# Two-layer transformer on one core: second buffers and earlier loads in the delta rule, its preparation moved, values laid by column

## The chip, the cores and the metric

The kernel runs on one core of a Trainium2 chip. The metric is the device time of one execution in microseconds (us), the median of several. TensorE is called PE (its weight loads PEld), VectorE DVE, ScalarE ACT, GpSimd POOL, and SyncE SP; nearly all transfers are issued by SP on one queue.

## The reference

The input is x, 4 x 1024 tokens of 128 numbers in fp32. Layer 0 is an attention of 16 heads of 8 within each token (the 16 heads attend to each other) and a feed-forward part whose inputs and weights are rounded to FP4 in blocks of 16. Layer 1 is a gated delta rule over time and a mixture of 16 experts, of which each token takes the best four.

```python
qkv = jnp.einsum('bnm,fm->bnf', x, Wqkv).reshape(b, n, N_HEADS, -1)
q, k, v = (qkv[..., :dh], qkv[..., dh:2 * dh], qkv[..., 2 * dh:])
attn = jax.nn.softmax(jnp.einsum('bnhd,bngd->bnhg', q, k) / SCALE, axis=-1)
out = jnp.einsum('bnhg,bngd->bnhd', attn, v)
...
def step(S, xs):            # the delta rule, 1024 steps of time, 16 heads, state 64 x 64
    kt, vt, qt, at, bt = xs
    v_old = jnp.einsum('bhij,bhj->bhi', S, kt)
    upd = vt - at[..., None] * v_old
    dS = upd[..., :, None] * kt[..., None, :]
    S = jnp.clip(at[..., None, None] * S + bt[..., None, None] * dS, -5.0, 5.0)
    return (S, jnp.einsum('bhij,bhj->bhi', S, qt))
...
x = x + attn_0(layernorm(x)) + fp4_ffn(layernorm(x))
xn = layernorm(x)
x = x + delta_rule(xn) + experts(xn)
```

## The kernel before

**Layer 0 and the experts** are one loop of nine iterations, g = 0 to 8, each over a group of four tiles of 128 tokens. In iteration g the engines compute attention and feed-forward of group g, and beside them the experts of group g-1, which are independent of it. Iteration 0 has no experts, iteration 8 nothing but experts. The program of each engine is written out in a fixed order: on PE and ACT the pieces of attention (turning `hid`, `xn` and `attn`, the projection to q, k and v) stand at fixed places between the experts (PE_PIECES, ACT_PIECES, the loop over `e`). On DVE `scores` multiplies q and k of all pairs of heads (L630) and sums (L633), `values` multiplies the softmax with v (L643) and sums (L645), `quantize` rounds to FP4 in nine parts (L244 to L255), `x_new` (L740) adds the results, `router_logits` and `router_combine` pick the experts. The tile `qkv` holds q, k and v of a head next to each other, 24 floats a head. L480 and L499 are the two matmuls of an expert, L339 and L355 ACT's work on their results, L280 POOL's sum; L421 is PE's transpose of whatever tile, L494 the last matmul of the experts' row.

**The preparation of the delta rule** follows the last expert. SP loads five weights, PE turns them in 40 transposes (L1514), ACT copies them out in ten copies (L1389), SP stores them again. The gates of all tokens go through exp and log (ACT L1373, L1375), a sum over time by a matmul with a triangle (L1502), a reciprocal (DVE L1779), transposes (L1498, L1506) and 24 stores. All engines wait until every store has landed (`PREP`).

**Layer 1** goes over c, eight pairs of heads, and in each over s, eight chunks of 128 tokens. One step is written once for each engine (`sync_step`, `tensor_step` and so on), and `run` calls it in eight filling steps, a loop of seven c of eight "main" steps, eight "last", eight "drain" and one more. A step works on several chunks: it projects, convolves and normalizes k and q of a chunk eight ahead (`n + AHEAD`), forms its matrix `lower` and stores it to lower_d; it projects v two chunks ahead; it completes the inverse of a chunk one ahead from the inverses of its 32-wide diagonal blocks; and it multiplies its own chunk with the state. PE's order in a step is half_products (L1564), u_products (L1575, L1578), the projection of k and q, output and state (L1601 to L1618), corner_products, projection of v, keys turned, gate projection, full_products, key products, full corner (L1726), output projection, w_product, values turned.

The inverses of the diagonal blocks of four chunks at a time are made by POOL in `invert_blocks` (L1240, L1244, L1246), in two pieces in the steps with s % 4 equal to 0 and 1, after ACT has turned them (L1458). In the step with s % 4 = 2 the result is stored to dinv_d, turned by ACT (L1431) and stored again; then the chunk's own parts are loaded, as in each other step: `corner` (two loads, L1115) and `inv_t` (four loads, L1118), with `lower_b` (L1107) ahead of them. Once in each c, at s = 0, `check_clip` (L1285) has POOL read a value that says whether the clip of the state could have acted.

On SP a step's loads stand in one queue. The load of `lower_b` has a wait ahead of it (L1105) for `s_inv[1]`, which PE signals when full_products has read the one buffer that there is.

## Time and profile before

| | us |
|---|---|
| median of 3 runs | 2717.61 |
| lowest, highest | 2715.39, 2721.03 |
| profiled execution, its own time | 2731.69 |
| its span in the trace | 2730.1 |
| busy: PE, DVE, ACT, POOL | 2070.8, 1840.7, 1524.6, 1067.1 |
| mean granted clock of TensorE | 0.852 |

All times of the trace are counted from the start of the span. The loop of layer 0 runs to 911, with a period of 102.4; the preparation to 970; the filling steps of layer 1 to 1116.3; its main steps to 2532.4. A row of the windows gives the stretch and its length, then the busy time of PE, PEld, DVE, ACT and POOL with the number of instructions in brackets, the granted clock of TensorE as a share of full speed, the share of time in which the DMA engines are busy, and GB/s. A row in order of time gives start, duration, engine, line, operation and tiles, and in square brackets the idle time ahead of it with what ended it. A matmul row may stand for many (x16), and its duration is then that of all.

### The profile page before, as it was taken

To read this page: it belongs to the slowest core of one execution; us is meant where nothing else is said; L and a number is where in the kernel's file an instruction comes from. 1 tells how busy PE (TensorE), PEld (TensorE's weight loads), DVE (VectorE), ACT (ScalarE), POOL (GpSimd) and SP (SyncE) were. 2 spreads that over 40 slices of the span, in tenths; PEclk is the share of its full clock that TensorE was granted. 3 is DMA by queue.
4 is the path that set the end of the run, shared out by engine and by line. 5 is a ranking of instruction groups with operands and counts; after the bars stand their busy time and mean duration, and the time that the engine had idled before them with its cause. 6 is when DMAs were issued, how large, how long until landed. Compare 5 with 4: busy or idle time off the path is not lost.

```text
span 2730.1 us, 56904 instructions
## 1 busy us (share of the span) xinstructions
PE 2070.8 (76%) x19734; PEld 1665.5 (61%) x19734; DVE 1840.7 (67%) x2822; ACT 1524.6 (56%) x3059; POOL 1067.1 (39%) x1408
## 2 busy tenths in 40 slices
PE   3387777777779445788888888888878888888786
PEld 1255555555556333677777777767667677767675
DVE  6897897897891144666767667667757667667432
ACT  2166466466465445666676566566566566566320
POOL 0033433433442205345445535535535534525510
PEclk9799899899898755798999788889888888888876
DMA  3000000000000344667676666666766776676543
GB/s 106 0 1 1 1 1 1 1 1 1 1 1 1 88 121 112 156 173 173 167 185 171 156 163 164 158 166 170 155 164 167 157 168 167 151 166 159 129 109 98
DMA packets 663850, 288.68 MB, mean 106 GB/s; under 512 B 220528, under 2 KB 648512, under 8 KB 663488
## 3 DMA queue, kind: packets, MB, share of 16 engines
q1 hardware_dynamic: 663488, 284.33, 42.6%
q8 instruction: 169, 2.77, 0.5%
q14 instruction: 193, 1.58, 0.2%
HBM read 141.66 MB, written 142.65 MB: 104 GB/s over the span
## 4 chain that ended last, share of the span: by engine, by line
PE 29%; DVE 26%; issue 13%; POOL 11%; ACT 8%; DMA 7%; SPq 6%; POOLq 1%; DVEq 0%; ACTq 0%
DVE prod L643 6%; DMA corner<-dinv_d 5%; POOL blocks_x L1246 5%; POOL block_prod L1244 4%; PE psum L1578 3%; PE psum L1528 3%; DVE attn L645 3%; PE psum L499 3%; SPq L1115 2%; PE psum L480 2%; PE psum L1575 2%; PE psum L471 2%; PE psum L1705 1%; PE psum L1604 1%; PE psum L1601 1%
## 5 line engine op out<-in xcount | busy, mean ns | idle before, releaser
L280 POOL TENSOR_TENSOR moe_sum<-moe_sum,weighted 128x512 f32<-128x512 f32 x128 | 263.5, 2058 | 486.4 <-ACT weighted L355 484.1
L499 PEld LDWEIGHTS psum<-w_all,hidden 128*128 128x128 f32 x2048 | 251.3, 194 | 76.1 <-issue 75.4
L480 PE MATMUL psum<-xn2T,w_all 128*128 128x512 f32 x512 | 264.1, 630 | 37.4 <-ACT hidden L339 37.4
L1246 POOL TENSOR_TENSOR blocks_x<-blocks_x,block_prod 128x30 f32<-128x30 f32 (+14 forms) x480 | 248.4, 518 | 44.6 <-issue 5.5
L499 PE MATMUL psum<-w_all,hidden 128*128 128x128 f32 x2048 | 252.5, 277 | 15.4 <-ACT hidden L339 15.4
L1244 POOL TENSOR_TENSOR block_prod<-blocks_l,blocks_x 128x30 f32<-128x30 f32 (+14 forms) x480 | 225.3, 469 | 36.4
L1264 POOL TENSOR_TENSOR rhs<-k_tok,neg_gamma 128x512 f32<-128x512 f32 x64 | 67.7, 1057 | 424.6 <-PE psum L1578 424.2
L339 ACT ACTIVATE hidden<-psum,b_t 128x512 f32<-128x512 f32 x256 | 172.9, 690 | 65.8 <-PE psum L480 64.9
L355 ACT ACTIVATE weighted<-psum,combine 128x128 f32<-128x128 f32 x480 | 136.5, 368 | 102.9 <-PE psum L499 102.9
L1474 ACT ACTIVATE decay<-decay,bias_s 128x128 f32<-128x128 f32 x512 | 156.5, 388 | 36.3 <-DVE bias_s L1920 36.3
L1528 PE MATMUL psum<-xn2T,w_kq 128*128 128x262 f32 x448 | 148.9, 489 | 33.9 <-DVE pmat L1963 33.9
L643 DVE TENSOR_TENSOR prod<-score,qkv 128x2048 f32<-128x2048 f32 x32 | 173.9, 5435 | 0.0
L1836 DVE SCALAR_TENSOR_TENSOR k_cols<-psum,conv_kq,k_cols 128x512 f32<-128x512 f32 x192 | 143.4, 747 | 31.6 <-ACT k_cols L1409 28.1
L1578 PE MATMUL psum<-rhs,inv_t 128*128 128x64 f32 x1024 | 164.0, 330 | 0.0
L1578 PEld LDWEIGHTS psum<-rhs,inv_t 128*128 128x128 f32 x1024 | 163.3, 250 | 0.0
L480 PEld LDWEIGHTS psum<-xn2T,w_all 128*128 128x128 f32 x512 | 94.2, 203 | 112.4 <-issue 52.5
L1256 POOL TENSOR_SCALAR_AFFINE_SELECT decay<-decay 128x1024 f32<-128x1024 f32 x64 | 69.9, 1092 | 227.6 <-DMA decay<-g_d 148.8
L1836 DVE SCALAR_TENSOR_TENSOR v_cols<-psum,conv_vg,v_cols 128x512 f32<-128x512 f32 x192 | 143.0, 745 | 23.1 <-ACT v_cols L1437 20.9
L1404 ACT ACTIVATE u_tok<-psum 128x512 f32<-128x512 f32 x64 | 38.2, 597 | 199.3 <-PE psum L1578 199.3
L1827 DVE TENSOR_REDUCE u_bound<-u_tok 128x64 f32<-128x512 f32 x64 | 43.8, 684 | 154.7 <-ACT u_tok L1404 151.6
L1836 DVE SCALAR_TENSOR_TENSOR q_cols<-psum,conv_kq,q_cols 128x512 f32<-128x512 f32 x192 | 142.9, 744 | 6.3 <-ACT q_cols L1414 4.2
L1528 PEld LDWEIGHTS psum<-xn2T,w_kq 128*128 128x128 f32 x448 | 104.2, 244 | 55.0 <-DVE pmat L1963 35.7
(261 smaller groups left out, 5122.6 us busy)
## 6 DMA issues: line engine op xcount, KB each, us to landing
decay<-g_d SPq DMA_DIRECT2D x65, 512.0 KB, 9.6
lower_d<-lower SPq DMA_DIRECT2D x64, 512.0 KB, 4.0
lower_b<-lower_d SPq DMA_DIRECT2D x64, 512.0 KB, 7.2
y_in<-y_d SPq DMA_DIRECT2D x65, 256.0 KB, 3.6
q_cols_d<-q_cols SPq DMA_DIRECT2D x64, 256.0 KB, 2.6
k_rows_d<-k_tok SPq DMA_DIRECT2D x64, 256.0 KB, 3.3
gamma<-gamma_d SPq DMA_DIRECT2D x128, 128.0 KB, 6.4
v_gate_d<-gate SPq DMA_DIRECT2D x64, 256.0 KB, 2.5
```

What stands on the lines that cost most here:

```text
L280: g_.tensor_tensor(moe_sum[:], moe_sum[:], weighted[:, n % 2], ALU.add).then_inc(s_acc, 1)
L339: a.activation(hidden[:, e % 3, k, :], H1_BANKS[u % 3][:, :], ACT.Gelu, bias=b1_t[:, u:u + 1]).then_inc(s_hg, 1)
L355: last = a.activation(dst[:, i, :], src[:, i * P:(i + 1) * P], ACT.Copy, scale=combine[:, m % 2, i, e:e + 1])
L480: t_.matmul(H1_BANKS[u % 3][:, :], w1_all[:, e, k * P:(k + 1) * P], xn2T[:, m * GTOK:(m + 1) * GTOK], start=True, stop=True).then_inc(s_h1, 1)
L499: last = t_.matmul(bank[:, i * P:(i + 1) * P], hidden[:, e % 3, k, i * P:(i + 1) * P], w2_all[:, e * HT + k, :], start=(k == 0), stop=(k = ...
L643: link(v.tensor_tensor(prod[:, i % 2, :].rearrange("p (h d g) -> p h d g", h=HEADS0, d=DH0), p.to_broadcast(wide), x_v.to_broadcast(wide), ...
L1244: then(g.tensor_tensor(prod, blocks_l[:, j, j + 1:BL][:, :, None].to_broadcast([P, m, j]), blocks_x[:, j, 0:j][:, None, :].to_broadcast([P ...
L1246: then(g.tensor_tensor(blocks_x[:, j + 1:BL, 0:j], blocks_x[:, j + 1:BL, 0:j], prod, ALU.subtract))
L1474: last = x.activation(decay[:, s % 2, i, :], decay[:, s % 2, i, :], ACT.Exp, bias=bias_s[:, i:i + 1])
L1528: last = t_.matmul(extended(bank_pair)[:, 2 * j:2 * j + 2, :], w, x_s[:, 2 * j:2 * j + 2, s * P - HALO:(s + 1) * P], start=True, stop=True)
L1578: last = t_.matmul(P7[:, col(HP * b + h, DH)], inv_t[:, sl, h * B + b, :], rhs[:, sl, h, b, 0, :], start=False, stop=(b == B - 1 and h == ...
L1836: v.scalar_tensor_tensor(out=dst, in0=extended(bank_pair)[:, :, k:k + P], scalar=at, in1=dst, op0=ALU.mult, op1=ALU.add).then_inc(chain if ...
```

## The change

1. The columns of the projection in layer 0 are permuted when its weights are copied: all q, then all k, then v with the heads innermost, so that L643 (after: L675) reads neighbouring floats where it read every 24th. The order of DVE's work in the loop is changed with it: the FP4 rounding of the next group is done whole ahead of x_new, the first scores' product of the next group stands behind it, and two tiles' scores come ahead of `router_logits`, the third ahead of `router_combine`.
2. The weights of the delta rule are loaded, turned and stored in iteration 0 of layer 0 (in tiles that are idle then), its gates prepared in iteration 8 between the experts.
3. `lower_b` and `corner` get two buffers each. Their loads and that of `inv_t` move to the head of SP's step, behind waits for half_products (`s_nt`) and for u_products (`s_u`). In steps with s % 4 = 2 the corner is still loaded behind the store of the inverse, now without waiting for the turned one. The last row of blocks is loaded at the head of the step s % 4 = 0 instead of the end of the one before.
4. In a step, ACT turns the blocks right behind the silu of k, and loads silu's table at the step's start; PE projects the gate ahead of turning the keys; DVE's taps of q come one place earlier. Tiles are placed otherwise in SBUF, so that the preparation's results find room beside layer 0.

```diff
-                x_v = qkv[:, g % 2, i, :].rearrange("p (g c) -> p c g", c=3 * DH0)[:, 2 * DH0:3 * DH0, :][:, None, :, :]
+                x_v = qkv[:, g % 2, i, 2 * D:3 * D].rearrange("p (d g) -> p d g", d=DH0)[:, None, :, :]
...
                 for e in range(SUMS):
+                    if g == 0 and e < 10:
+                        turn_weights(pe, e)
+                    if not l0 and e == 2:
+                        sum_gates(pe)
+                    if not l0 and e == 3:
+                        turn_sums(pe)
+                    if not l0 and e == 8:
+                        turn_gates(pe)
...
                 if nxt:
-                    quantize_xn(g + 1, (0, 6))
+                    quantize_xn(g + 1, (0, 9))
                 if l0:
                     dve.wait_ge(s_out0, g + 1)
                     dve.wait_ge(s_xplus, g + 1)
...
-        corner = sb1("corner", [P, NI, 2 * BL])
+        corner = sb1("corner", [P, 2, NI, 2 * BL])
...
+            if z.vg_on:
+                sp.wait_ge(s_nt, nth(b1))
+                sp.wait_ge(s_st_low, nth(m, 16))
+                waited(sp)
+                sp.dma_start(lower_b[:, z.sm % 2], lower_rows(z.cm, z.sm)).then_inc(s_ld_lower, 16)
+                if s % 4 != 2:
+                    load_corners(sp, z)
+                    load_inverses(sp, z)
...
-            if z.vg_on:
-                sp.wait_ge(s_inv[1], nth(b1))
-                sp.wait_ge(s_st_low, nth(m, 16))
+                sp.wait_ge(s_st_x, 16 * (z.group + 2))
                 waited(sp)
-                sp.dma_start(lower_b[:], lower_rows(z.cm, z.sm)).then_inc(s_ld_lower, 16)
-            if z.sub_on and s % 4 == 2:
-                sp.wait_ge(s_st_x, 32 * (z.group + 2))
-            if z.vg_on:
...
+                load_corners(sp, z)
...
+        def load_inverses(sp, z):
+            mine = slice((z.sm % 4) * QB * NI, (z.sm % 4 + 1) * QB * NI)
+            if z.out_on:
+                sp.wait_ge(s_u, nth(z.n))
+                waited(sp)
...
+            if z.kq_on:
+                x.preload_act_table_set("silu_and_others")
...
             if z.kq_on:
                 act.wait_ge(s_tapk, nth(a))
                 x.activation(k_cols[:], k_cols[:], ACT.Silu).then_inc(s_silk, 1)
+            if z.sub_on and s % 4 == 0:
+                act.wait_ge(s_ld_blocks, (z.group + 1) * 32)
+                x.activation(blocks_x[:], blocks_l[:].rearrange("p j i -> p i j"), ACT.Copy, scale=-1.0).then_inc(s_turn, 1)
```

DVE in the loop of layer 0, from the end of one group's moments to the router of the next, before:

```order
L601 TENSOR_SCALAR scale<-scale 128x4
L253 SCALAR_TENSOR_TENSOR qy<-qy,qm 128x512
L254 TENSOR_TENSOR qy<-qy,qm 128x512
L255 TENSOR_TENSOR xq<-qy,qs 128x512
L604 RECIPROCAL scale<-scale 128x4
L605 TENSOR_TENSOR xn<-xn,scale 128x512
L630 TENSOR_TENSOR prod<-qkv 128x2048
L633 TENSOR_REDUCE score<-prod 128x256
L653 TENSOR_TENSOR logits<-psum,rb_bc 128x64
L654 TENSOR_TENSOR gates<-psum,rb_bc 128x128
L656 TENSOR_REDUCE row_max<-logits 128x4
L657 TENSOR_TENSOR logits<-logits,row_max 128x64
```

The same place after:

```order
L632 TENSOR_SCALAR scale<-scale 128x4
L661 TENSOR_TENSOR prod<-qkv 128x2048
L635 RECIPROCAL scale<-scale 128x4
L636 TENSOR_TENSOR xn<-xn,scale 128x512
L665 TENSOR_REDUCE score<-prod 128x256
L661 TENSOR_TENSOR prod<-qkv 128x2048
L665 TENSOR_REDUCE score<-prod 128x256
L685 TENSOR_TENSOR logits<-psum,rb_bc 128x64
L686 TENSOR_TENSOR gates<-psum,rb_bc 128x128
L688 TENSOR_REDUCE row_max<-logits 128x4
L689 TENSOR_TENSOR logits<-logits,row_max 128x64
L661 TENSOR_TENSOR prod<-qkv 128x2048
```

The three last parts of the rounding have gone ahead of x_new, and the first product of the scores stands where they stood; a second product and its sum come ahead of the router's logits.

SP in a main step with s % 4 = 1, 3 or 0, without its semaphore rows, before:

```order
L1073 DMA decay<-g_d 128x8x128
L1091 DMA y_d<-y_out 512x1x128
L1096 DMA gamma<-gamma_d 64x4x128
L1107 DMA lower_b<-lower_d 128x8x128
L1115 DMA corner<-dinv_d 32x8x32
L1115 DMA corner<-dinv_d 64x8x32
L1118 DMA inv_t<-dinv_d 32x8x32
L1124 DMA v_gate_d<-gate 128x4x128
L1130 DMA q_cols_d<-q_cols 512x1x128
```

After:

```order
L1115 DMA decay<-g_d 128x8x128
L1133 DMA lower_b<-lower_d 128x8x128
L1222 DMA corner<-dinv_d 32x8x32
L1222 DMA corner<-dinv_d 64x8x32
L1231 DMA inv_t<-dinv_d 32x8x32
L1145 DMA y_d<-y_out 512x1x128
L1150 DMA gamma<-gamma_d 64x4x128
L1164 DMA v_gate_d<-gate 128x4x128
L1170 DMA q_cols_d<-q_cols 512x1x128
```

The loads of `lower_b`, `corner` and `inv_t` (whose three further rows of the same kind are left out) have gone from behind y_d and gamma to right behind the load of decay.

ACT in iteration 8 of layer 0, at the first experts, before:

```order
L394 ACTIVATE xn2T<-psum 128x512
L339 ACTIVATE hidden<-psum,b_t 128x512 x3
L403 ACT_TABLE_LOAD
L403 ACTIVATE logits<-logits 128x64
L339 ACT_TABLE_LOAD
L339 ACTIVATE hidden<-psum,b_t 128x512 x2
L355 ACTIVATE moe_sum<-psum,combine 128x128 x4
```

After:

```order
L409 ACTIVATE xn2T<-psum 128x512
L352 ACTIVATE hidden<-psum,b_t 128x512 x3
L417 ACT_TABLE_LOAD
L420 ACTIVATE logits<-logits 128x64
L1442 ACTIVATE gates<-gates 128x1024
L1444 ACTIVATE lower_b<-gates 128x1024
L352 ACT_TABLE_LOAD
L352 ACTIVATE hidden<-psum,b_t 128x512 x2
L368 ACTIVATE moe_sum<-psum,combine 128x128 x4
```

The exp (`gates`) and the log (into `lower_b`) of the gates stand between the router's exp and the second expert's hidden; before, they came behind the last expert.

## Rows read from the trace of the kernel before

**Rows 1.** The page, part 4: shares of the chain that ended last.

```profile
PE 29%; DVE 26%; issue 13%; POOL 11%; ACT 8%; DMA 7%; SPq 6%; POOLq 1%; DVEq 0%; ACTq 0%
```

**Rows 2.** Windows: stretch, length, busy PE, PEld, DVE, ACT, POOL, clock, DMA share, GB/s.

```profile
206.00:308.40 102.40, 77.72 (x424) 55.66 (x424) 87.66 (x80) 61.70 (x131) 40.40 (x20) 0.92 0.00 1
...
829.00:911.00 82.00, 74.99 (x425) 54.92 (x423) 9.66 (x31) 54.37 (x127) 30.54 (x24) 0.94 0.00 1
911.00:970.00 59.00, 12.68 (x59) 10.57 (x60) 11.28 (x8) 12.78 (x19) 2.94 (x6) 0.56 0.62 153
...
1116.30:2532.40 1416.10, 1184.54 (x14175) 1008.23 (x14176) 971.51 (x1887) 886.83 (x1736) 662.35 (x1084) 0.87 0.68 165
```

**Rows 3.** Groups of DVE's instructions by form, 206 to 309 us.

```profile
L643 DVE TENSOR_TENSOR prod<-score,qkv 128x2048 f32<-128x2048 f32 x5 | 27.2, 5438 | 0.0
L630 DVE TENSOR_TENSOR prod<-qkv 128x2048 f32<-128x2048 f32 x4 | 9.5, 2387 | 0.0
...
L633 DVE TENSOR_REDUCE score<-prod 128x256 f32<-128x2048 f32 x4 | 9.1, 2286 | 0.1
```

**Rows 4.** Instructions in order of time, PE and DVE, 206 to 309 us.

```profile
212.61 1.12 PE L421 MATMUL psum<-ident,attn 128*128 128x128 f32 x4 [9.63 <-DVE attn L731]
219.98 0.69 DVE L740 TENSOR_TENSOR x_new<-x_plus,psum 128x512 f32<-128x512 f32 x1 [4.57 <-PE psum L510]
272.31 1.12 PE L480 MATMUL psum<-xn2T,w_all 128*128 128x512 f32 x2 [2.75 <-ACT hidden L339]
280.67 0.90 PE L421 MATMUL psum<-ident,hid 128*128 128x128 f32 x3 [5.46 <-DVE hid L255]
281.37 3.21 PE L480 MATMUL psum<-xn2T,w_all 128*128 128x512 f32 x4
288.53 1.88 PE L480 MATMUL psum<-xn2T,w_all 128*128 128x512 f32 x4
```

**Rows 5.** Instructions in order of time, 905 to 975 us, three engines.

```profile
905.72 1.15 PE L494 MATMUL psum<-b_rows,combine_t 16*128 16x128 f32 x8
917.02 6.55 DVE L1779 RECIPROCAL gates<-gates 128x1024 f32<-128x1024 f32 x1 [1.68 <-ACT lower_b L1375]
923.63 1.97 PE L1498 MATMUL psum<-ident,gates 128*128 128x128 f32 x8 [16.76 <-DVE gates L1779]
970.01 0.78 ACT L1409 ACTIVATE k_cols<-psum,conv_kq 128x512 f32<-128x512 f32 x1 [33.43 <-PE psum L1526]
```

**Rows 6.** Waits, 1116 to 2532 us: total, times, longest.

```profile
PE psum L1564 <- DMA corner<-dinv_d: 81.3, 31, 5.5
```

**Rows 7.** PE in order of time: starts of half_products in five steps.

```profile
1388.79 0.69 PE L1564 MATMUL psum<-corner,lower_b 32*32 32x32 f32 x32
1408.94 0.69 PE L1564 MATMUL psum<-corner,lower_b 32*32 32x32 f32 x32
1815.24 1.06 PE L1564 MATMUL psum<-corner,lower_b 32*32 32x32 f32 x32 [4.84 <-DMA corner<-dinv_d]
1842.24 0.69 PE L1564 MATMUL psum<-corner,lower_b 32*32 32x32 f32 x32
1995.03 0.69 PE L1564 MATMUL psum<-corner,lower_b 32*32 32x32 f32 x32
```

**Rows 8.** POOL and ACT in order of time, around two inversions.

```profile
1835.21 0.15 POOL L1240 MEMSET blocks_x<- 128x32 f32 x1 [5.83 <-ACT blocks_x L1458]
1874.68 1.09 POOL L1256 TENSOR_SCALAR_AFFINE_SELECT decay<-decay 128x1024 f32<-128x1024 f32 x1 [0.47 <-POOL blocks_x L1246]
1931.21 0.18 POOL L1285 TENSOR_TENSOR flag<-within,no 1x1 int32<-1x1 int32 x1
1940.64 0.16 POOL L1240 MEMSET blocks_x<- 128x32 f32 x1 [9.25 <-issue]
1980.65 1.97 ACT L1431 ACTIVATE blocks_l<-blocks_x 128x1024 f32<-128x1024 f32 x1 [3.39 <-POOLq L1249]
```

**Rows 9.** The page, part 6: DMA issues, count, KB each, us to landing.

```profile
lower_b<-lower_d SPq DMA_DIRECT2D x64, 512.0 KB, 7.2
```

More of the change, by code:

```diff
@@ new lines, in sum_gates, with turn_sums, turn_gates @@
+        def sum_gates(pe):
+            pe.wait_ge(s_const, 5)
+            pe.wait_ge(s_prep_a, 2)
+            nc.tensor.matmul(BANK_A[:, :], tri[:], log_ab[:, :, 0:H1], start=True, stop=True).then_inc(s_prep_t, 1)
+        def turn_sums(pe):
+            pe.wait_ge(s_prep_v, 3)
+            for j in range(4):
+                last = nc.tensor.transpose(BANK_B[:, col(j)], neg_g[:, j, :], ident[:])
+            last.then_inc(s_prep_t, 1)
+        def turn_gates(pe):
+            pe.wait_ge(s_prep_v, 5)
+            pe.wait_ge(s_prep_a, 5)
+            for m, bank in enumerate((BANK_A, BANK_B)):
```

285 lines of the change are left out of this document (159 added, 126 removed).

## The prediction

> **What bounds the kernel now.** I read the page first: one core, and a chain that ended last of which no engine holds more than 29% [rows 1]. So no engine is the bound of the whole, and the span has to be cut into stages. The windows do that [rows 2]. A group of layer 0 repeats every 102.40 us; DVE is busy 87.66 of it and PE 77.72. The delta rule's preparation (911 to 970) has PE busy 12.68 of 59.00. The loop of layer 1 takes 1416.10 us for 56 steps, 25.3 a step and 202.3 for each c; there no engine is near full (PE 1184.54, DVE 971.51, ACT 886.83, POOL 662.35), DMA engines are at 0.68. The first is a stage with two engines near their limit, the second is latency, the third is a ring of waits.
>
> In layer 0 the forms of DVE show where its time lies [rows 3]: the product of the values, L643, takes 5.438 us for 128x2048, and the product of the scores, L630, 2.387 for as many elements. Both multiply fp32 from SBUF; L630 reads 8 neighbours at a time, L643 reads a value every 24 floats. The order of time shows who waits [rows 4]: PE waits 5.46 us for hid (from L255) and then runs four L480 in 3.21 where others take 1.88, so it comes out of the wait at half clock; DVE in turn waits 4.57 for the output product. The two engines wait for each other once in each group.
>
> In layer 1 each step starts with half_products, L1564, which waits 81.3 us in all, in 31 steps, for the corner that is loaded from dinv_d [rows 6]. The starts of L1564 give the length of steps [rows 7]: 1388.79 to 1408.94 is 20.15 with no wait; 1815.24 to 1842.24 is 27.00, after a wait of 4.84. After that wait L1564 itself takes 1.06 for what takes 0.69 at full clock, and so do the matmuls behind it for some 8 us, which I put at 3.9 more: the wait costs twice.
>
> **The change, part by part.**
>
> *Values by column.* Four L643 a group. With the values of one column side by side, its nearest row is L630: 2.39. So DVE gets back 4 x (5.44 - 2.39) = 12.2 us of its 87.66 in a group. That alone isn't the gain, since PE has 77.72 of work and its own waits. I replay the group with the new order on DVE: quantize of the next group stands whole ahead of x_new, the scores' product of the next group is in front of its moments, two score tiles come ahead of the router. What remains in front of hid is shorter by the products moved away from there, some 4.5 us (one L630 and one sum, 2.39 + 2.29, from the same view). PE then resumes at about 276.2 instead of 280.67, loses 1.3 us less at half clock (3.21 against 1.88) and arrives at the transposes of attn (212.61 + 102.4 = 315.0) at 299.6; attn, 12.2 + 4.5 earlier, is ready at 297.4. So PE no longer waits there and the half clock behind that wait goes too, 1.2. The period becomes 102.4 - (315.0 - 299.6) - 1.2 = 85.8, that is 16.6 less, and PE is the bound. Seven such groups give 116, the first group, which has no experts beside it and hence gains the products alone, 12.6: **129 us**. Upper bound of the gain: DVE's idle too gone, 20 a group, 150. Lower bound: if L643 stays at 5.44, only the reordering, some 5 a group, 35.
>
> The Trainium skill, "VectorE: DVE Perf Modes", section "Mode 1× (REGULAR) — the baseline", says that an fp32 operand with an odd stride works in this mode as any other; its table gives 2293 ns for 2048 fp32 elements. L630 agrees with that (2387), L643 doesn't (5438) [rows 3]. By the rule the stride can't be the reason and nothing would be gained from another layout.
>
> *Preparation moved.* From the end of the last expert's row, L494 ending at 906.9, to the first k_cols at 970.01 are 63 us [rows 5]; of these the load and projection that any order needs take about 4, so 58.9 go. The weights' part (40 transposes, ten copies, 7 MB of traffic) goes to g=0, where no expert runs; it must be stored before ACT copies xn2T at g=1, which comes some 100 us later, against 59 us that the whole needed in its old place: cover enough. What moves to g=8 isn't free, because PE is the bound of the experts: it is busy 74.99 of 82.00 in that stage [rows 2]. In line there: the exp and log of the gates on ACT, 1024 elements each, 2.9 by the 0.78 that ACT takes for 512 [rows 5]; the sum's matmul 1.0, half of the four L480 of 1.88 [rows 4]; twelve transposes 1.85, where eight take 1.97 at half clock [rows 5]; exp and copy of the sums with two table loads, for which PE waits some 2.5, as in layer 0 where such an insertion makes it wait 2.75 [rows 4]: 8.3 us. **58.9 - 8.3 = 50.6**. The reciprocal (6.55 us [rows 5]) and its two copies lie on DVE, which is busy only 9.66 us there [rows 2]. If all of it were hidden, 59; if the stores of the gates (24 issues, after PE's last transposes) end behind the experts, some 15 come back, 36.
>
> *Corner and lower doubled, loads at the head.* Before, the load of lower_b waits for full_products of the same step, and on SP the corner and the inverses stand behind it; lower_b needs 7.2 us from issue to landing [rows 9], and L1564 of the next step waits for them. Now they wait only for L1564 (the corner) and for L1578 of the same step (the inverses, some 4 us in), and have some 15 us to land. Behind SP's new waits stand y_d, gamma, the gate and q; they are issued some 6 us later than the head, and are wanted only late in the step or in the next one. So the wait of L1564 goes in steps where the corner exists already: those with s not 2 modulo 4.
> What is late next? The clean step of 20.15 [rows 7] shows the floor: DVE from one lower to the next, which needs 20.2. And the inversion of the blocks on POOL, once in four steps. Take the second half of a c (s=4 to 7): POOL starts the chain at 1835.21 and ends it just ahead of 1874.68, 39.0 us [rows 8]. Before, it waits for ACT's turn, 20 us into the step (1815.24 to 1835.21). Now the turn stands behind the silu of k and the chain can start at 12.5, when POOL is through with gamma_q; it ends at 51.5, which is 10 us into s=6, where ACT is about to reach it. So this half goes by its steps: 21.3 (the first has 1.98 of work for the corner's product in it), 20.3, 20.9, and 22.8 for s=7 with the bound's scan: 85.3. First half (s=0 to 3): POOL has the clip check ahead of the chain, 1931.21 to 1940.64, 9.4 us in this c [rows 8], 5.5 in the shortest of the seven. So 12.5 + 5.5 to 9.4 + 39.0 = 57 to 61, and from the end of the chain to s=3 are 14.4 (from 1980.65, when ACT turns its result, to 1995.03 [rows 7, 8]), because store, turn, store and two loads follow each other: 71 to 75, and 20.3 for s=3. The c becomes 177 to 180; I take 179. **7 x (202.3 - 179) = 163 us**.
> Bounds: at the floor of 20.2 everywhere except at the check, 171 (219 in all); with no better steps than the fastest c of before, 190.5, only 83.
> The filling steps and the last ones have the same ring but fewer of the loads; I take 8 and 12, **20 us**, between 0 and 35.
>
> *The small ones.* The silu table's load on ACT (1.28) ahead of its need, the gate projection in front of keys_turned and DVE's order of the taps are inside the 20.2 to 21.3 already, at nothing apart; if they help they move the floor, which is the third rival.
>
> **Sum.** 129 + 51 + 163 + 20 = 363. The profiled execution took 2731.7 us, so 2368.7 in a profile. The median of the three runs is 2717.6, 14.1 less; in the same proportion the time is about **2355 us**.
>
> **The rivals.**
> 1. *Layer 1 doesn't get to its floor* (0.22). DMA is at 0.68; the same bytes in 179 us for each c make 0.77, now with 1.25 MB asked for at one moment at a step's head; Longer landings, or late loads of decay on POOL, would leave the c at 190.5, the fastest of before. Then 7 x 11.5 = 80 more: 2435.
> 2. *L643 stays as it is* (0.12), because the broadcast of score and not the stride costs it. Layer 0 gains 35 instead of 129: 2449. For it: the product's form has four dimensions where L630 has fewer. Against it: both broadcast both ways, only the step differs. This is also what the skill's rule would give.
> 3. *Steps below the forecast* (0.12): the clip's value is ready when POOL asks for it, and the gate projection fills PE so that the clock stays high. A c of 171: 2300.
> 4. *Slower than before* (0.02). SP is one queue: with the head's loads waiting for L1578, the stores behind them (y_d, gate, q) are late, then the next step's decay, and POOL waits for it. SP issues some 18 transfers a step, about 14 us with gaps by my estimate. It decides once this queue needs over 28.5 us a step: 25.3 as before and the 180 us of layer 0 and preparation spread over 56 steps. At 28.7 the time would be 2730.
>
> **How the numbers follow.** 0.52 for the forecast, with its own range 2320 to 2395 (layer 0 between 105 and 140, layer 1 between 140 and 185). With rivals 1 and 3 and half of 2 the range is 2298 to 2448. A measurement here tells 0.2% (5 us) apart. Faster 0.97, within 0.01, slower 0.02.
>
> **What would show it.** L643 near 2.4 us; period of layer 0 near 86 with PE waiting for hid less than 2; k_cols of the first step some 10 us behind the last L494; L1564 no longer waiting for the corner except at s=3, and steps of 20 to 23; POOL's chain starting 12 us into s=4 and about 20 into s=0. The prediction is wrong if the period of layer 0 stays over 92, or if steps of layer 1 get a new wait, for inv_t, decay or lower_b, above 2 us.

## The result, and the profile after

The changed kernel takes 2546.3 us, the median of four runs, against 2719.3 for the kernel before on the same chip: a ratio of 0.9364 with an interval of 0.9347 to 0.938. It is faster by 173 us; 2355 had been forecast and the range ended at 2448. The profile says where the missing 191 us are. Layer 0 and the preparation gave nearly what was forecast. The main steps of layer 1, from which 163 us were expected, gave nothing. In the traces 184 us are saved (2730.1 to 2545.9) of the 363 that the prediction sums up. The other 12 or so lie in its last step: it took 14 us off because the profiled execution before was that much above the median, and the one after is only 1.1 above its own (2547.4 against 2546.3).

The windows of the kernel after, for one group of layer 0, for the last row of experts and for the main steps of layer 1 (columns as in [rows 2]):

```profile
185.60:271.20 85.60, 76.08 (x427) 55.23 (x426) 77.98 (x80) 61.25 (x131) 29.04 (x19) 0.98 0.00 1
...
708.00:792.00 84.00, 77.02 (x430) 56.58 (x428) 20.22 (x41) 57.81 (x128) 25.90 (x21) 0.94 0.11 22
...
942.39:2362.22 1419.83, 1132.06 (x14176) 979.21 (x14175) 964.73 (x1888) 876.89 (x1737) 663.49 (x1084) 0.88 0.68 165
```

Layer 0's period has fallen from 102.40 to 85.60, PE is busy for 76.08 us of it and its granted clock is at 0.98 (0.94 in the group behind it). The main steps take 1419.83 us where they took 1416.10, with the same DMA share of 0.68: 202.8 us for each c against 202.3.

The groups of DVE's work by form, 200 to 300 us, answer to [rows 3]; the two rows of x_new under them are from the view of one line (first and last start), after and before:

```profile
L675 DVE TENSOR_TENSOR prod<-score,qkv 128x2048 f32<-128x2048 f32 x4 | 9.3, 2331 | 0.0
```

```profile
L781 DVE TENSOR_TENSOR x_new<-x_plus,psum x8: 686/686/689, 109.0 to 708.0; 128x512 f32<-128x512 f32 x8
```

```profile
L740 DVE TENSOR_TENSOR x_new<-x_plus,psum x8: 686/689/690, 122.1 to 829.1; 128x512 f32<-128x512 f32 x8
```

The product of the values takes 2.33 us instead of 5.44 (2.39 in the mean of 24 from 186 to 700 us). The last x_new stands at 708.0 instead of 829.1, 121.1 earlier.

PE and ACT in order of time at the end of the experts, the answer to [rows 5]:

```profile
792.12 1.15 PE L517 MATMUL psum<-b_rows,combine_t 16*128 16x128 f32 x8
```

```profile
798.78 0.78 ACT L1473 ACTIVATE k_cols<-psum,conv_kq 128x512 f32<-128x512 f32 x1
```

From the start of the experts' last matmul to the first k_cols are 6.7 us where 64.3 were. That is 57.6 us less. The experts' part between the last x_new and this matmul has grown from 76.6 to 84.1, 7.5 us, for the gates' work in it. So k_cols starts at 798.8 instead of 970.0: 171.2 us are saved there (121.1 + 57.6 - 7.5), and all of them are left at the end.

Layer 1. The waits from 942 to 2362 us (total, times, longest), to be held against [rows 6]:

```profile
POOL blocks_x L1298 <- ACT blocks_x L1495: 130.5, 14, 12.9
PE psum L1799 <- ACT full_prod L1526: 121.1, 25, 12.2
ACT blocks_x L1495 <- DMA blocks_l<-lower_d: 119.4, 14, 11.9
...
PE psum L1637 <- DMA corner<-dinv_d: 36.4, 11, 5.0
```

The wait for the corner has gone from 81.3 to 36.4 us. But ACT has a wait that it never had: in each of the 14 steps with s % 4 = 0 it stands at the turn of the blocks (L1495), 8.5 us in the mean, until their last row has come. ACT's own rows in order of time show what stands behind it:

```profile
1656.49 0.61 ACT L1492 ACTIVATE k_cols<-k_cols 128x512 f32<-128x512 f32 x1
1668.37 1.94 ACT L1495 ACTIVATE blocks_x<-blocks_l 128x1024 f32<-128x1024 f32 x1 [11.26 <-DMA blocks_l<-lower_d]
1670.21 0.77 ACT L1504 ACTIVATE v_cols<-psum,conv_vg 128x512 f32<-128x512 f32 x1
1670.87 0.59 ACT L1509 ACTIVATE k_square<-psum 128x512 f32<-128x512 f32 x1
```

and SP's rows in the same step show why the row is late:

```profile
1657.12 0.49 SPq L1115 DMA_DIRECT2D decay<-g_d  x1
1658.08 0.37 SPq L1237 DMA_DIRECT2D blocks_l<-lower_d  x1
1658.78 2.79 SPq L1133 DMA_DIRECT2D lower_b<-lower_d  x1
1661.75 6.03 SPq L1222 DMA_DIRECT2D corner<-dinv_d  x2
1668.04 2.43 SPq L1231 DMA_DIRECT2D inv_t<-dinv_d  x4
```

The step began on PE at 1646.70. The head of SP's step is 10.4 us behind that, for SP still has the stores of the step before to issue (in the mean of the seven c the load of decay is issued 11.6 us into s = 0, 8.9 into s = 4 and 4.7 to 7.3 into the others); the row of blocks is asked for at 1658.1, right behind 512 KB of decay, and ACT is ready for it at 1657.1. The two loads of the corner then need 6.03 us merely to be issued.

DMA issues in the main steps of the kernel after (KB each, median us to landing):

```profile
lower_b<-lower_d SPq DMA_DIRECT2D x56, 512.0 KB, 10.7
...
dinv_d<-blocks_x SPq DMA_DIRECT2D x14, 512.0 KB, 11.7
...
blocks_l<-lower_d SPq DMA_DIRECT2D x14, 128.0 KB, 9.2
corner<-dinv_d SPq DMA_DIRECT2D x56, 32.0 KB, 8.1
```

and of the kernel before, the same view, 1116 to 2532 us:

```profile
lower_b<-lower_d SPq DMA_DIRECT2D x56, 512.0 KB, 7.5
...
dinv_d<-blocks_x SPq DMA_DIRECT2D x14, 512.0 KB, 7.3
...
blocks_l<-lower_d SPq DMA_DIRECT2D x14, 128.0 KB, 2.8
corner<-dinv_d SPq DMA_DIRECT2D x56, 32.0 KB, 5.3
```

All four now land later after their issue. The bytes are the same, but they are asked for together; the experiments 8 and 9 below show that for the corner. The starts of L1637 give the mean length of a step by its s, seven each (s = 0 to 7), worked out from the trace:

| kernel | s=0 | 1 | 2 | 3 | 4 | 5 | 6 | 7 | c |
|---|---|---|---|---|---|---|---|---|---|
| before | 29.1 | 22.8 | 26.8 | 23.7 | 26.4 | 22.0 | 27.4 | 24.1 | 202.3 |
| after | 34.6 | 19.8 | 24.3 | 23.0 | 32.8 | 19.9 | 24.6 | 23.7 | 202.8 |

Six of eight steps became shorter, by 11.5 us together, and the 11.9 us that s = 0 and s = 4 grew took all of it back.

### The profile page after: what moved, and what is told of

It reads as the page before. It is cut to its first block, busy times and chain, and to the rows that moved or that the text cites. A ratio compares the mean times of both kernels' runs of the same rounds, so it can differ in the third digit from the quotient of the medians.

```text
span 2545.9 us, 57027 instructions
## 1 busy us (share of the span) xinstructions
PE 1997.6 (78%) x19734; PEld 1623.4 (64%) x19734; DVE 1752.5 (69%) x2824; ACT 1510.2 (59%) x3058; POOL 995.1 (39%) x1409
## 4 chain that ended last, share of the span: by engine, by line
PE 25%; SPq 19%; DMA 15%; issue 14%; DVE 11%; POOL 10%; ACT 7%; POOLq 1%; ACTq 0%; DVEq 0%
PE psum L522 6%; DMA dinv_d<-blocks_x 6%; PE psum L503 5%; DMA blocks_l<-lower_d 5%; SPq L1222 5%; POOL blocks_x L1304 4%; POOL block_prod L1302 4%; SPq L1231 3%; DMA lower_d<-lower 3%; PE psum L494 2%; SPq L1191 2%; SPq L1150 1%; PE psum L1778 1%; PE psum L444 1%; PE psum L1601 1%
## 5 line engine op out<-in xcount | busy, mean ns | idle before, releaser
L287 POOL TENSOR_TENSOR moe_sum<-moe_sum,weighted 128x512 f32<-128x512 f32 x128 | 192.5, 1504 | 459.5 <-ACT weighted L368 457.1
L522 PEld LDWEIGHTS psum<-w_all,hidden 128*128 128x128 f32 x2048 | 258.4, 199 | 74.5 <-issue 72.8
L503 PE MATMUL psum<-xn2T,w_all 128*128 128x512 f32 x512 | 253.8, 607 | 41.5 <-ACT hidden L352 41.5
L522 PE MATMUL psum<-w_all,hidden 128*128 128x128 f32 x2048 | 260.9, 283 | 15.4 <-ACT hidden L352 15.4
L1302 POOL TENSOR_TENSOR block_prod<-blocks_l,blocks_x 128x30 f32<-128x30 f32 (+14 forms) x480 | 225.8, 470 | 36.4
L1799 PE MATMUL psum<-inv_t,full_prod 64*64 64x64 f32 x1024 | 88.1, 249 | 132.9 <-ACT full_prod L1526 132.3
L1799 PEld LDWEIGHTS psum<-inv_t,full_prod 64*64 64x64 f32 x1024 | 79.5, 161 | 142.3 <-SPq L1056 129.0
L1601 PE MATMUL psum<-xn2T,w_kq 128*128 128x262 f32 x448 | 139.5, 465 | 34.2 <-DVE pmat L2046 34.0
L1651 PE MATMUL psum<-rhs,inv_t 128*128 128x64 f32 x1024 | 149.8, 311 | 0.0
L1651 PEld LDWEIGHTS psum<-rhs,inv_t 128*128 128x128 f32 x1024 | 148.8, 231 | 0.0
L1762 PE MATMUL psum<-corner,lower_b 64*64 64x64 f32 x1024 | 72.2, 221 | 76.6 <-DVE inv_t L2082 69.0
```

Of the source, the lines that this page charges most:

```text
L287: g_.tensor_tensor(moe_sum[:], moe_sum[:], weighted[:, n % 2], ALU.add).then_inc(s_acc, 1)
L503: t_.matmul(H1_BANKS[u % 3][:, :], w1_all[:, e, k * P:(k + 1) * P], xn2T[:, m * GTOK:(m + 1) * GTOK], start=True, stop=True).then_inc(s_h1, 1)
L522: last = t_.matmul(bank[:, i * P:(i + 1) * P], hidden[:, e % 3, k, i * P:(i + 1) * P], w2_all[:, e * HT + k, :], start=(k == 0), stop=(k = ...
L1302: then(g.tensor_tensor(prod, blocks_l[:, j, j + 1:BL][:, :, None].to_broadcast([P, m, j]), blocks_x[:, j, 0:j][:, None, :].to_broadcast([P ...
L1601: last = t_.matmul(extended(bank_pair)[:, 2 * j:2 * j + 2, :], w, x_s[:, 2 * j:2 * j + 2, s * P - HALO:(s + 1) * P], start=True, stop=True)
L1651: last = t_.matmul(P7[:, col(HP * b + h, DH)], inv_t[:, sl, h * B + b, :], rhs[:, sl, h, b, 0, :], start=False, stop=(b == B - 1 and h == ...
```

## The experiments

The kernels were timed in five groups, each on one chip with the kernel before beside it: its medians are 2719.3, 2720.8, 2731.4, 2709.5 and 2717.4 us. So kernels of different groups are compared by their ratio to it, and a difference of ratios is turned into us with 2719. "Row" is the load of the last row of blocks. All but the last two keep the changed kernel's layer 0 and preparation as they are. The theory at first was that the late row alone holds the steps; the rival, that the transfers do, whatever their order.

**1. The row alone put back.**

```diff
-            if z.sub_on and s % 4 == 0:
-                sp.wait_ge(s_st_low, nth(a - 1, 16))
-                waited(sp)
-                load_blocks(sp, lower_d[c, NS - 1:NS] if s == 0 else lower_d[c + 1, s - 1:s], 3)
...
+                if s % 4 == 3:
+                    sp.wait_ge(s_st_low, nth(a, 16))
+                    waited(sp)
+                    load_blocks(sp, lower_d[c + 1, s:s + 1], 3)
```

> The changed kernel with one load put back: the last row of blocks is loaded at the end of the step s % 4 = 3, ahead of the next load of decay, as before the change. Theory (the load of 128 KB, issued behind decay's 512 KB and just ahead of lower's 512 KB, lands 9 us later, and ACT stands at the turn until then): the wait of ACT for blocks (97.6 us in 12 steps) goes, the steps s % 4 = 0 fall from 34 to 21 to 24 us, and the time falls by 130 to 170, to some 2380 to 2415. Rival (the DMA engines or SP's queue hold these steps in any order): the wait only changes its name, for corner or decay, and the time stays within 30 us of 2546.

Measured: 2494.0 us, ratio 0.9148 (0.9122 to 0.9173). That is 0.0216 below the changed kernel, some 59 us, not 130 to 170. Its steps are 25.4, 23.7, 26.9, 20.7, 28.2, 20.6, 26.7, 24.9, a c of 197.1 (40 us less in the seven c; the rest of the 59 is outside them or between executions). Waits and issues of its main steps:

```profile
PE psum L1637 <- DMA corner<-dinv_d: 55.5, 21, 7.3
...
ACT blocks_x L1495 <- DMA blocks_l<-lower_d: 41.7, 10, 8.1
```

```profile
blocks_l<-lower_d SPq DMA_DIRECT2D x14, 128.0 KB, 2.8
corner<-dinv_d SPq DMA_DIRECT2D x56, 32.0 KB, 9.6
```

The row lands in 2.8 us again and ACT's wait falls from 119.4 to 41.7, s = 0 from 34.6 to 25.4. But part of the wait comes back under the corner's name, whose landing is now 9.6. Nearly all that is left of ACT's wait is in s = 4, where SP comes to ask for the row only 13 to 15 us into the step in five of seven c. The late row was one cause and not the only one; of the two theories each had a part.

**2. The turn alone put back** (ACT L1495 behind the silu of q; the row stays late).

```diff
-            if z.sub_on and s % 4 == 0:
-                act.wait_ge(s_ld_blocks, (z.group + 1) * 32)
-                x.activation(blocks_x[:], blocks_l[:].rearrange("p j i -> p i j"), ACT.Copy, scale=-1.0).then_inc(s_turn, 1)
...
                 x.activation(q_cols[:, s], q_cols[:, s], ACT.Silu).then_inc(s_silq, 1)
+            if z.sub_on and s % 4 == 0:
+                act.wait_ge(s_ld_blocks, (z.group + 1) * 32)
+                x.activation(blocks_x[:], blocks_l[:].rearrange("p j i -> p i j"), ACT.Copy, scale=-1.0).then_inc(s_turn, 1)
```

> The changed kernel with ACT's turn of the blocks put back behind the silu of q; the load stays at the head of s % 4 = 0. Theory (late load): the turn is reached some 5 us later, and v_cols, k_square, gate and k_tok are no longer behind it; the wait is 4 to 6 us instead of 9, some 5 us less in each of 16 steps: 2450 to 2490. Rival (the early turn alone is at fault, the load is in time for the old place): the wait goes whole, 2400 or less.

Measured: 2524.7, ratio 0.926 (0.9232 to 0.9287), 28 us less than the changed kernel, where 56 to 96 had been expected. The wait itself is as the theory said, 4.9 us in the mean where it was 8.5:

```profile
ACT blocks_x L1522 <- DMA blocks_l<-lower_d: 68.6, 14, 10.3
```

So the row is too late for the old place of the turn as well; the load's move is at fault, and while the row is late the turn's move makes it worse.

**3. Both put back** (the two diffs together).

> Both put back: load of the last row at the end of s % 4 = 3, turn behind the silu of q. Theory (late load): no wait at the turn, the chain on POOL starts some 6 us later than in the run with the load alone put back, which costs where POOL's chain bounds, in the first half of a c: 0 to 8 us for each c, 2390 to 2450. Rival (the early turn is the fault): the same as with the turn alone put back.

Measured: 2506.7, ratio 0.9196 (0.9173 to 0.9219), 13 us above the first kernel: with the row in time, the early turn is worth something, as the theory had it. The time itself is above the expected 2390 to 2450, as the first kernel's was above its own range.

**4. The loads of lower_b, corner and inv_t late** (row early; both buffers stay double).

```diff
-                sp.wait_ge(s_nt, nth(b1))
...
+            if z.vg_on and s % 4 != 2:
+                sp.wait_ge(s_inv[1], nth(b1))
+                sp.wait_ge(s_st_low, nth(m, 16))
+                waited(sp)
+                sp.dma_start(lower_b[:, z.sm % 2], lower_rows(z.cm, z.sm)).then_inc(s_ld_lower, 16)
+                load_corners(sp, z)
+                load_inverses(sp, z)
```

> The first of these kernels (last row loaded early), with the loads of lower_b, corner and inv_t at their old place on SP behind gamma and with the old wait for full_products; both buffers stay double. It prices the early loads alone. Theory (early loads are worth the wait of L1564 and the half clock behind it, some 5 us in three of four steps): 100 to 170 slower than the kernel with the last row early, 2500 to 2560. Rival (with the last row in time the loads at the head earn little): within 40 us of it.

Measured: 2525.8, ratio 0.9255 (0.9216 to 0.9293), 32 us slower than the first kernel; the rival was right. Here the corner lands as fast as before the change, and is waited for 91.7 us:

```profile
corner<-dinv_d SPq DMA_DIRECT2D x56, 32.0 KB, 5.4
```

```profile
PE psum L1640 <- DMA corner<-dinv_d: 91.7, 39, 6.0
```

So the early loads with the row in time gain 32 us, where all of layer 1's main steps were to give 163: asked for earlier, the corner also takes 4.2 us longer. SP's issue time, summed instruction by instruction over the main steps, says the same: the corner's two loads take 146 us of SP before the change, 151 here, 244 after the change and 244 in the first kernel. The c is 200.4 here, as in the old program (202.3, and 200.0 in the sixteenth kernel): without the early loads the other edits to layer 1, the early turn among them, give nothing that these traces can tell.

**5. Fewer bytes.** Four stores of 256 KB in each step (q, k, v, gate) are read only if the state's clip has acted. Here they are cut to 16 of 128 partitions, on the first kernel.

```diff
-                sp.dma_start(q_cols_d.rearrange("c p b (s t) -> c s p b t", t=P)[c + 2, s], q_cols[:, s]).then_inc(s_st_q, 16)
+                sp.dma_start(q_cols_d.rearrange("c p b (s t) -> c s p b t", t=P)[c + 2, s][0:16], q_cols[0:16, s]).then_inc(s_st_q, 16)
```

> The kernel with the last row early, and the four 256 KB stores of q, k, v and gate that only the branch for a clipped state reads are cut to 16 of 128 partitions: as many issues on SP, 0.9 MB fewer in each step (of some 3.5). The copies that the clip's branch would need are left out; it isn't taken. Theory A (transfers stand behind each other: bytes asked for at once make the corner, the inverse's store and the blocks land late): landings shorten and a c falls from 197 to 180 to 188, so 60 to 120 us less, 2375 to 2435. Theory B (SP's issues are the bound, by their number): under 25 us less. Theory C (POOL's inversion with the clip check bounds a c): under 25 us less.

Measured: 2459.6, ratio 0.9005 (0.8981 to 0.9029), 0.0143 below the first kernel, 39 us; a c of 191.1. The DMA share falls from 0.69 to 0.59, and the inverse's store lands in 6.2 us instead of 9.3. The saving is less than theory A's 60, more than B and C allow.

**6. Fewer issues as well**: the same stores and the one of the norms are left out, SP increments their semaphores instead.

```diff
-                sp.dma_start(q_cols_d.rearrange("c p b (s t) -> c s p b t", t=P)[c + 2, s], q_cols[:, s]).then_inc(s_st_q, 16)
+                sp.sem_inc(s_st_q, 16)
```

> The same four stores and the small one of the norms left out altogether: five issues fewer in each step, some 4 us of SP's time. Theory A: like the run with small stores, within 30 us. Theory B: 100 us or more below the kernel with the last row early, and 60 or more below the one with small stores. Theory C: within 25 us of 2494.

Measured: 2404.3, ratio 0.8795 (0.8768 to 0.8822), 96 us below the first kernel and 55 below the fifth, with as many GB/s as there (136). Steps of 23.4, 23.4, 26.0, 20.6, 23.8, 19.8, 23.4, 23.0: a c of 183.4. Its main steps:

```profile
corner<-dinv_d SPq DMA_DIRECT2D x56, 32.0 KB, 9.4
```

```profile
ACT blocks_x L1492 <- DMA blocks_l<-lower_d: 13.4, 6, 2.6
PE psum L1634 <- DMA corner<-dinv_d: 7.0, 7, 2.6
```

The corner still takes 9.4 us to land, and is hardly waited for: SP comes to its head sooner (decay is issued 5.7 us into the step in the mean of all, 8.9 in the first kernel, 7.8 in the fifth). With 39 us for the bytes and 55 for the stores' place on SP both theories have a part; C, POOL's inversion as what holds the first kernel, is out. The 55 us aren't SP's issuing alone: a store left out takes with it the wait ahead of it for its data, and the last eighth of the bytes. The eighth kernel shows how little issuing alone may be worth.

**7. The inverse's store first** (in s % 4 = 2 ahead of decay and lower_b, on the first kernel).

```diff
+            if z.sub_on and s % 4 == 2:
+                sp.wait_ge(s_subx, z.group + 1)
+                waited(sp)
+                sp.dma_start(dinv_d[0, z.group], blocks_x[:]).then_inc(s_st_x, 16)
             if z.kq_on:
                 sp.wait_ge(s_pm, nth(a - 1, 2))
```

> The kernel with the last row early, and in the step s % 4 = 2 the store of the inverse (dinv_d from blocks_x) stands ahead of the loads of decay and lower_b instead of behind them. Theory A: the store lands in some 6 us instead of 9 to 13, the corner of that step with it, s % 4 = 2 falls from 26.8 by 3 to 5 us: 14 x 4 = 55 us less, some 2440. Theory C, or the finding that SP now waits for POOL at its head: no change or up to 30 slower.

Measured: 2528.9, ratio 0.9252 (0.9227 to 0.9278), 28 us slower than the first kernel. The step s = 2 grew from 26.9 to 31.5: in the first half of a c POOL isn't ready when SP comes to its head, and all that SP has to issue stands behind that wait (decay is issued 14.8 us into s = 2 instead of 7.5). A place in SP's queue is only good as long as its data are there.

**8. Decay behind the corner** (on the first kernel: the load of decay moved behind the loads of lower_b, corner and inv_t).

```diff
-            if z.kq_on:
-                sp.wait_ge(s_pm, nth(a - 1, 2))
-                waited(sp)
-                load_decay(sp, c + 1 + (s + 1) // NS, (s + 1) % NS)
             if z.sub_on and s % 4 == 2:
                 sp.wait_ge(s_subx, z.group + 1)
                 waited(sp)
                 sp.dma_start(dinv_d[0, z.group], blocks_x[:]).then_inc(s_st_x, 16)
+            if z.kq_on:
+                sp.wait_ge(s_pm, nth(a - 1, 2))
+                waited(sp)
+                load_decay(sp, c + 1 + (s + 1) // NS, (s + 1) % NS)
```

> The kernel with the last row early, and the load of decay (512 KB) stands behind the loads of lower_b, corner and inv_t at the head of SP's step. Theory A: the corner lands some 3 us earlier after its issue, its wait in L1637 (46 us in all) goes, but decay comes some 6 us later and POOL waits for it where it has no slack: 20 to 50 less. Theory B or C: within 15 us.

Measured: 2503.3, ratio 0.9164 (0.9133 to 0.9194): the same as the first kernel within both intervals. That isn't because the order doesn't matter. The waits of its main steps:

```profile
POOL decay L1314 <- DMA decay<-g_d: 175.2, 27, 11.4
PE psum L1637 <- DMA corner<-dinv_d: 27.8, 10, 6.0
```

Without decay ahead of it the corner lands in 4.2 us instead of 9.6, and PE's wait for it is halved (27.8 for 55.5). But decay is issued 12.6 us into the step in the mean instead of 8.9, and POOL waits 175.2 us for it where it waited 81.2: one wait has taken the other's place. SP has also lost issue time, 891 us in all in the main steps for 1050 (the corner's loads 86 for 244), and the c is 196.1 for 197.1. So less issue time on SP didn't by itself shorten the steps.

**9 to 11. Another queue.** The load of decay issued by ACT behind silu's table (9), the five stores issued by ACT at the end of its step (10), both (11).

```diff
             if z.kq_on:
                 x.preload_act_table_set("silu_and_others")
+                act.wait_ge(s_pm, nth(a - 1, 2))
+                waited(act)
+                load_decay(act, c + 1 + (s + 1) // NS, (s + 1) % NS)
```

> The kernel with the last row early, and the load of decay is issued by ACT instead of SP, at the start of ACT's step (another queue). All bytes stay. Theory A and B together (SP's issues stretch, and land late, because they stand behind 512 KB of decay in one queue): the issue of the corner gets shorter than 4.4 us a step, its landing shorter than 9.6, a c falls from 197 to 185 to 192: 2410 to 2460 on the clock of the earlier runs. Rival D (the 16 DMA engines themselves are what is full, whatever queue asks): within 20 us of 2494.

> The kernel with the last row early, and the five stores of q, k, v, gate and norms are issued by ACT at the end of its step instead of by SP. All bytes stay and ACT has some 2.8 us more in each step. Theory B (SP's time in each step): of the 94 us that leaving them out gives, 40 to 70 come here: 2425 to 2455. Rival D: within 20 us of 2494. If ACT's added time is on the path: slower than 2494.

> Both moves together: decay and the five stores on ACT. If SP's queue bounds the step, both gains add to 80 to 120: 2375 to 2415, a c near 183. If ACT becomes the bound: no better than the better of the two.

Measured: 0.9209 (0.918 to 0.9237), 0.9169 (0.9135 to 0.9202) and 0.9298 (0.9269 to 0.9328) of the kernel before, where the first kernel has 0.9148. None gained. With decay on ACT's queue the corner's issue on SP falls from 244 to 133 us, its landing from 9.6 to 4.6, and PE waits 12.9 us for it instead of 55.5. But the store of lower now lands in 6.2 us instead of 4.1, and the row, which can only be asked for behind that store, is waited for longer, 59.0 us instead of 41.7. The row itself still lands in 2.8:

```profile
lower_d<-lower SPq DMA_DIRECT2D x56, 512.0 KB, 6.2
...
corner<-dinv_d SPq DMA_DIRECT2D x56, 32.0 KB, 4.6
```

```profile
ACT blocks_x L1495 <- DMA blocks_l<-lower_d: 59.0, 8, 9.3
...
PE psum L1637 <- DMA corner<-dinv_d: 12.9, 6, 3.4
```

With the stores on ACT, ACT has the issues on its path (half_prod waits 36.4 us for the norms' store in 1150 us). The twelfth kernel parts the queue from the bytes.

**12. No stores for the clip, and decay on ACT's queue.**

> The five stores for the clip's branch left out, and decay's load issued by ACT, the row early. It takes away bytes, SP's issues and the queue ahead of the corner together. If the steps that the prediction gave (177 to 180 a c) are right once the transfers are out of the way: a c of 176 to 182, 2360 to 2400. If something else (POOL's inversion, ACT) holds the c at 183: the same as with the stores left out alone, 2390 to 2410.

Measured: 2438.9, ratio 0.8982 (0.8944 to 0.902), 51 us *slower* than the sixth, a c of 188.8. The row lands in 7.7 us where it takes 2.8 with decay on SP's queue:

```profile
blocks_l<-lower_d SPq DMA_DIRECT2D x14, 128.0 KB, 7.7
```

It isn't the second queue by itself, for with it the ninth and the fourteenth kernel have 2.8. Here SP, without the stores, asks for the row 2 to 4 us behind ACT's issue of decay in 13 of 14 steps; in the ninth kernel it is about 10 us or more behind it in 11 of 14, and decay lands in 10.0. On two queues as on one, the row is late where it is asked for right behind the 512 KB. That the late row makes up the 51 us is not shown. The expectation was wrong in both its branches.

**13. The row ahead of the stores of k** (on the first kernel), **14. both put back, and decay on ACT.**

> The kernel with the last row early; the load of that row now stands right behind the store of lower, ahead of the stores of k and of the norms (which it follows in the first of these kernels). If ACT's wait for the row (32 us in 8 steps of that kernel) is still on the path: 10 to 30 less, some 2465 to 2485. If the bytes and not this load hold the c: within 10.

> The kernel with both put back (row early, turn behind the silu of q), and decay's load issued by ACT. With decay on ACT's queue the steps s % 4 = 0 were 30 us long, because the lower's store landed late and ACT stood at the early turn, while the other steps fell to 20 to 25. If that was all that kept the other queue from paying: the c falls to 188 to 192, 2420 to 2455. If the DMA engines are the limit whatever queue asks: 2490 to 2510.

Measured: 0.9203 (0.9166 to 0.9239) and 0.9158 (0.912 to 0.9196). Neither differs from the first kernel's 0.9148 by more than the intervals. ACT's wait for the row is 24.6 us instead of 41.7 in the trace of the thirteenth, but that trace is of the fastest of its five executions (2474.6, the median is 2496.5), so what the rest of this wait costs stays open. The early turn wasn't all that kept the second queue from paying.

**15. Stride 8 in the values' product** (the changed kernel, v laid head by head).

```diff
-                x_v = qkv[:, g % 2, i, 2 * D:3 * D].rearrange("p (d g) -> p d g", d=DH0)[:, None, :, :]
+                x_v = qkv[:, g % 2, i, 2 * D:3 * D].rearrange("p (g d) -> p d g", d=DH0)[:, None, :, :]
```

> The changed kernel with the values laid head by head (stride 8 floats in the product L675) instead of by column. It tells whether stride or only the distance of 24 floats made the old product slow. If any step wide enough costs the same: L675 near 5.4 us and the period of layer 0 about 100. If the cost goes with the distance: 3 to 4 us. If neighbouring isn't needed: 2.3.

Measured once: 2586.1 us, and the product's form in 200 to 300 us:

```profile
L675 DVE TENSOR_TENSOR prod<-score,qkv 128x2048 f32<-128x2048 f32 x4 | 15.9, 3987 | 0.0
```

3.99 us with a step of 8 floats, 5.44 with 24, 2.33 with neighbours, in the product's own form: the step between the values read one after the other is the cause, and its size counts. Layer 0's period is 93.2.

**16. The layout alone, on the kernel before.**

> The kernel before with the columns permuted and nothing else: DVE's order, the preparation and layer 1 as before. The product of the values falls from 5.44 to 2.33 us. If the layout carries layer 0's gain: the period falls from 101 to 88 to 90, 100 us less in all, some 2615 to 2630. If the new order of DVE carries it: 40 us less or fewer.

Measured: 2616.6, ratio 0.9642 (0.9593 to 0.969), 97 us faster. Its x_new:

```profile
L745 DVE TENSOR_TENSOR x_new<-x_plus,psum x8: 686/688/689, 110.4 to 735.3; 128x512 f32<-128x512 f32 x8
```

The last one starts at 735.3, so the layout gives 93.8 of layer 0's 121.1 us and the new order of DVE with it 27.3. The scores' product takes 2.39 us here as before and 2.68 in the changed kernel (mean of 24); so that came with the new order and not with the layout, and why is open. Its layer 1 is the old program and has a c of 200.0 in this trace against 202.3: between traces, a c of the same program differs by some 2 us.

## Why the prediction was wrong, point by point

- **Layer 0: right.** Forecast 129 us by a period of 85.8; it is 85.6, and 121.1 us came, since the mean period before was 101.0 over the seven groups and not the 102.4 of the one that was replayed. The step that L643 would cost what L630 costs (2.39) held with 2.33, and the fifteenth and sixteenth kernel show stride and layout as the cause. The second rival, that the stride isn't it, is refuted. The Trainium skill ("VectorE: DVE Perf Modes", section "Mode 1× (REGULAR) — the baseline") says that fp32 and weird strides "all work" in this mode; it doesn't say that a stride is free, which is how the prediction read it. Read so, it doesn't hold for this product: the 2293 ns of that page's table for an fp32 `tensor_tensor` fits the 2331 of the neighbouring reads alone.
- **Preparation: right.** Forecast 58.9 less and 8.3 put into the experts; measured 57.6 and 7.5, 50.1 for 50.6 in all. Two small figures of the working don't follow from their sources: twelve transposes at full clock are 1.48 by the row of eight at half clock in 1.97, not 1.85, and in layer 0 attn is ready at 298.3 (315.0 less 12.2 and 4.5), not 297.4. Neither carries the sum.
- **Layer 1: the failed step.** It is the term of 163 us, "7 x (202.3 - 179)", which measured -3.7 us. Two sentences of it failed. First, "the turn stands behind the silu of k and the chain can start at 12.5": the turn needs the last row of blocks, whose load the same change moves from ahead of decay to behind it, and from landing in 2.8 us to 9.2. The prediction moved the turn and left that load's own move out of the sum. POOL's chain starts 21.7 us into s = 4 and not 12.5; its length, 39.1 us, is the 39.0 of the forecast. Putting the row back gives 59 us. Second, the loads at the head "have some 15 us to land": in s = 0 and 4 SP's step begins some 10 us behind PE's (decay at 1657.12 for the step that PE begins at 1646.70), and I counted from PE's. The kernel before had shown it too, with 11.9 us in the mean of these two steps, and 6.8 in the step that PE begins at 1889.14:

```profile
1885.91 1.22 SPq L1115 DMA_DIRECT2D corner<-dinv_d  x2
...
1895.90 1.06 SPq L1073 DMA_DIRECT2D decay<-g_d  x1
```

The loads are asked for together with decay, take SP longer to issue, and those of lower_b and the corner land 3.2 and 2.8 us later. With the row in time the early loads are worth 32 us in all.
- **The steps were possible, the transfers were not.** With the stores for the clip left out the c is 183.4, near the 177 to 180 of the forecast. Its first half is 93.4, inside the 91 to 95 that the prediction works out (71 to 75 to s = 3, and 20.3); its second half is 90.0 where 85.3 were forecast, and POOL's chain starts 14.3 us into s = 4. So the first half and POOL's chain were sized rightly. Of the 23.8 us by which the c missed the forecast the row explains 5.7, the bytes of the stores 6.0 and their place on SP, issue and wait together, 7.7 (202.8, 197.1, 191.1, 183.4), taken off in this order; the 4.4 that stay are the second half's. These are differences of single traces, each good to some 2 us. Over seven c they are 40, 42 and 54 us; the ratios of whole executions (0.9364, 0.9148, 0.9005, 0.8795) give 59, 39 and 57.
- **The first rival was the right one**, longer landings included, with too mild a price: it gave a c of 190.5, "the fastest of before", as the worst. Nothing in the trace made the fastest of seven a floor for a new order, and the lower bound of the term should have been nothing or less.
- **Filling, last and drain steps:** forecast 8 and 12, measured 2.7 and 14.0, 3.3 short in all.
- **The third and fourth rival** didn't come: single steps reached 19.8 us, under the floor of 20.2, but no c came near 171; and SP's queue, though part of what holds the steps, never needed 28.5 us in the mean.
- **The signs** that were named told it apart: period 85.6, PE's wait for hid all but gone (0.5 us in six groups), k_cols 6.7 us behind the start of the experts' last matmul, but steps up to 34.6 us, PE still waiting for the corner (36.4 us), POOL's chain 23.5 and 21.7 us into s = 0 and 4, and a new wait of 8.5 us in the mean, ACT's for the row. The list of waits to fear had inv_t, decay and lower_b in it, and not the row.

What stays open: why the second half of a c is 90.0 and not 85.3 with the stores gone, and how much of the fifty-five microseconds between the fifth and sixth kernel is SP's issue time and how much its waits for data (k, norms) ahead of its next head, since leaving a store out takes away both. The best complete kernel of these is the first, 0.9148 of the time before; it beats the changed one by putting back four lines.

## What to carry to other kernels

When a consumer is moved earlier, list what it reads and look up each producer's place after the change, transfers first; here one edit was to pull the reader forward by 7 us and another pushed its load back behind 512 KB. A load issued earlier isn't a load landed earlier while the queue ahead of it carries as many bytes: count from where the issuing engine's step begins, not from the consumer's, and take landing times from a row with the same neighbours in the queue. When a reordering changes nothing, look whether one wait went and another came, as in the eighth kernel. A term bounded by the best case seen before is not bounded.

## What the runs showed of the hardware that was not expected

- A product of fp32 tiles on DVE, 128x2048, takes 2.33 us with neighbouring reads, 3.99 with a step of 8 floats and 5.44 with 24.
- The same small load (128 KB) lands 2.8 us after its issue ahead of a 512 KB load and 9.2 behind it. A second queue didn't spare it that: 7.7 us where ACT's queue had been given the 512 KB some 3 us before (kernel 12), 2.8 where that was mostly 10 us before (kernel 9).
- Issuing isn't a fixed price: the pair of corner loads takes SP 1.22 us (at 1885.91 before the change) or 6.03 (at 1661.75 after). In the mean of the main steps it is 4.4 us behind decay and lower_b (first kernel), 2.4 with decay on the other queue (kernel 9), 2.7 at the old place (kernel 4) and 1.5 with decay behind it (kernel 8).
